# Slot attention, experts and a gelu FFN on one core: five gelu buffer pairs, a lag of three units, the first stream loaded alone, new orders on four engines

### Which function is being tuned?

```python
for _ in range(3):                                   # layer 0, slots = layernorm(x)
    q = rmsnorm(slots, slot_norm_w) @ Wq.T
    attn = softmax(einsum("bkd,bmd->bkm", q, k) * D ** -0.5, axis=-2)
    attn = attn / (attn.sum(-1, keepdims=True) + 1e-6)
    slots = gru_cell(attn @ v, slots, wih, whh, bih, bhh)
x = x + tanh(g_xattn[0]) * slots
x = x + tanh(g_ffn[0]) * top2_of_8_experts(layernorm(x))
x = x + tanh(g_xattn[1]) * attention(layernorm(x), ctx, ctx)
...                                                  # layer 1 FFN, xf = layernorm(x)
h = gelu(einsum("td,edh->eth", xf, W1) + b1)         # 8 experts, 512 hidden
expert_out = einsum("eth,ehd->etd", h, W2) + b2
x = x + tanh(g_ffn[1]) * einsum("etd,te->td", expert_out, top2_weights(xf @ Wr + br))
```

### Which lines change?

It makes a fifth pair hh, hl; the early weights wih, whh, wq0 and wk0 lose their own tiles and lie in the tile late, which is used later, so the load of wo1 into it waits for the three products that read them. LAG goes from 2 to 3. The first half of x is loaded as two streams of 128 KB (one for each of sequences 0 and 1) in place of one of 256 KB, and the first statistics and roots are made for each. WARM goes from 9 to 8, and a warm-up product moves into slot_query_keys. The lists of calls of GpSimd, ScalarE, VectorE and TensorE are new. No other function changes.

```diff
-        wq0 = sb("wq0", [P, D])
-        wk0 = sb("wk0", [P, D])
-        wih = sb("wih", [P, G3, D])
-        whh = sb("whh", [P, G3, D])
...
-        NH = 4
+        NH = 5
...
+        wih, whh = (late[:, a, 0:G3 * D].rearrange("p (g d) -> p g d", d=D) for a in range(2))
+        wq0, wk0 = (late[:, a, G3 * D:HW] for a in range(2))
...
-        LAG = 2
-        WARM = 9
+        LAG = 3
+        WARM = 8
...
+        def part(s):
+            return min(s, 2)
+        def part_tiles(p):
+            return half_tiles(1) if p == 2 else tiles(p)
...
             def halves(h):
-                sp.dma_start(x_tok[:, half_tiles(h), :], x_v[:, half_tiles(h), :]).then_inc(ld_x[h], 16)
+                for p in ((2,) if h else (0, 1)):
+                    sp.dma_start(x_tok[:, part_tiles(p), :], x_v[:, part_tiles(p), :]).then_inc(ld_x[p], 16)
...
+            sp.wait_ge(wihT_ps, 1)
+            sp.wait_ge(whhT_ps, 1)
+            sp.wait_ge(mq_ps, 1)
             sp.dma_start(wo1, a1_Wo.rearrange("(n p) d -> p n d", p=DH)).then_inc(ld_wo, 16)
...
-            def first_rstd(h):
-                pool.wait_ge(ln0_var, 2 * h + 2)
+            def first_rstd(p):
+                pool.wait_ge(ln0_var, 2 * p + 2)
...
-            first_rstd(0); context_rstd(0); first_slot_rstd(0); first_rstd(1); center_tokens(1); context_rstd(1)
+            first_rstd(0); first_slot_rstd(0); first_rstd(1); first_slot_rstd(1); context_rstd(0); center_tokens(0)
...
-            update_gate(2, 3); candidate(2, 3); update_gate(3, 3); candidate(3, 3)
-            for n in range(0, 4):
+            norm_high(1, 3); attn_keys(2); update_columns(3, 3); gelu(0); gelu(1); reset_gate(3, 3); router_tanh(0)
+            gelu(2); update_gate(3, 3); norm_high(2, 1); candidate(3, 3)
+            for n in range(3, 6):
...
-            def first_stats(h):
-                dve.wait_ge(ld_x[h], 16)
-                for t in range(HT * h, HT * h + HT):
+            def first_stats(p):
+                each = range(part_tiles(p).start, part_tiles(p).stop)
+                dve.wait_ge(ld_x[p], 16)
+                for t in each:
...
                 pe.matmul(PS[:, 5, 0:D], wk0[:, :], wq0[:, :], start=True, stop=True).then_inc(mq_ps, 1)
+                warm_up(1)
...
-            update_gates(2, 3); candidate(2, 3); update_gates(3, 3); norm_columns(0, 3); norm_columns(1, 3)
-            candidate(3, 3); up(0); router(0); up(1); slot_tokens(2); up(2); attn_keys(2); slot_tokens(3); down(0)
+            norm_columns(0, 3); norm_columns(1, 3); slot_tokens(2); attn_keys(2); update_columns(3, 3); up(0)
+            router(0); up(1); attn_values(2); router_tokens(0); update_gates(3, 3); up(2); up(3); norm_columns(2, 1)
+            candidate(3, 3); down(0); up(4); down(1); route_logits(2); slot_tokens(3); attn_keys(3); experts(2, 0, 0)
...
-            sum_tokens(1); down(62); down_half(0); down_half(1); last_tokens(0, 1); last_tokens(1, 1)
+            down(59); up(63); down(60); down(61); sum_tokens(1); down(62); down_half(0); down_half(1)
+            last_tokens(0, 1); last_tokens(1, 1)
```

More of the change, by code:

```diff
@@ L748, in _ @@
[L748 to L752, removed]
@@ new lines, in _ @@
+            update_columns(1, 1); hidden(2, 1); attn_key_weights(); update_gate(0, 1); candidate(0, 1)
+            reset_gate(1, 1); rstd_rows(2, 1); squares(0, 2); update_gate(1, 1); first_slots(3); candidate(1, 1)
+            hidden(0, 2); squares(1, 2); rstd_rows(0, 2); gate_high(); hidden(3, 1); exps(2, 1); exps(0, 2)
+            hidden(1, 2); rstd_rows(3, 1); slot_values(0, 2); rstd_rows(1, 2); slot_values(2, 1); exps(3, 1)
+            exps(1, 2); slot_values(1, 2); update_columns(0, 2); slot_values(3, 1); update_columns(2, 1)
@@ new lines, in _ @@
+            reset_gate(0, 2); update_columns(1, 2); update_gate(0, 2); candidate(0, 2); reset_gate(2, 1)
+            reset_gate(1, 2); gates(); squares(0, 3); update_gate(2, 1); update_columns(3, 1); update_gate(1, 2)
+            candidate(1, 2); hidden(0, 3); candidate(2, 1); reset_gate(3, 1); rstd_rows(0, 3); squares(1, 3)
+            squares(2, 2); hidden(1, 3); exps(0, 3); update_gate(3, 1); slot_values(0, 3); candidate(3, 1)
+            rstd_rows(1, 3); squares(3, 2); hidden(2, 2); rstd_rows(2, 2); update_columns(0, 3); hidden(3, 2)
@@ new lines, in _ @@
+            exps(1, 3); reset_gate(0, 3); slot_values(1, 3); update_gate(0, 3); candidate(0, 3); exps(2, 2)
+            rstd_rows(3, 2); slot_values(2, 2); update_columns(1, 3); exps(3, 2); folded_values(); reset_gate(1, 3)
+            slot_values(3, 2); update_columns(2, 2); update_gate(1, 3); candidate(1, 3); attn_keys(0); norm_high(0, 1)
+            attn_keys(1); update_columns(3, 2); norm_high(1, 1); reset_gate(2, 2); update_gate(2, 2); candidate(2, 2)
+            route_tanh(0); reset_gate(3, 2); route_tanh(1); squares(2, 3); scale_experts(0, 0); hidden(2, 3)
@@ new lines, in _ @@
+            update_gate(3, 2); scale_experts(1, 0); candidate(3, 2); scale_experts(0, 1); rstd_rows(2, 3)
+            scale_experts(1, 1); exps(2, 3); slot_values(2, 3); squares(3, 3); hidden(3, 3); normalise(0, 2)
+            query_columns(0); normalise(1, 2); update_columns(2, 3); query_columns(1); attn_exps(0); reset_gate(2, 3)
+            rstd_rows(3, 3); weight_columns(0); attn_exps(1); update_gate(2, 3); weight_columns(1); exps(3, 3)
+            candidate(2, 3); slot_values(3, 3); normalise(0, 3); load_gelu(); normalise(1, 3); norm_high(0, 3)
@@ L774, in _ @@
-            for n in range(13, 16):
+            attn_keys(3); gelu(6); route_tanh(2); norm_high(3, 1); gelu(7); scale_experts(2, 0); route_tanh(3)
+            for n in range(8, 11):
                 gelu(n)
-            normalise(2, 2); gelu(16); query_columns(2); gelu(17); normalise(3, 2); query_columns(3); gelu(18)
-            gelu(19); attn_exps(2); attn_exps(3); gelu(20); weight_columns(3); gelu(21); gelu(22); weight_columns(2)
-            for n in range(23, 27):
+            scale_experts(3, 0); scale_experts(2, 1); gelu(11); scale_experts(3, 1)
@@ L779, in _ @@
+            for n in range(12, 16):
                 gelu(n)
-            normalise(3, 3); gelu(27); normalise(2, 3); norm_high(3, 3); gelu(28); norm_high(2, 3)
-            for n in range(29, 32):
+            normalise(3, 2); gelu(16); gelu(17); query_columns(3); gelu(18); normalise(2, 2); query_columns(2)
+            gelu(19); gelu(20); attn_exps(2); attn_exps(3); gelu(21); weight_columns(2); gelu(22); weight_columns(3)
+            for n in range(23, 28):
+                gelu(n)
+            normalise(3, 3); normalise(2, 3); gelu(28); norm_high(2, 3); norm_high(3, 3)
@@ L782, in _ @@
+            for n in range(29, 33):
                 gelu(n)
             router_tanh(1)
-            for n in range(32, 63):
+            for n in range(33, 63):
                 gelu(n)
@@ L1168, in _ @@
-            gate_output(3); gelu_low(17); attn_max(2); attn_max(3); gelu_low(18); gelu_low(19); gate_output(4)
-            for n in range(20, 23):
-                gelu_low(n)
-            add_attention(3); norm_stats(3, 3); gelu_low(23); add_attention(2); norm_offset(3, 3); gelu_low(24)
-            norm_stats(2, 3); gelu_low(25); norm_offset(2, 3); normalise_odd(3, 3); normalise_odd(2, 3); gelu_low(26)
-            gate_output(5); gelu_low(27); norm_low(3, 3); norm_low(2, 3); gelu_low(28); gelu_low(29); router_bias(1)
@@ L1174, in _ @@
-            gelu_low(30); router_top(1); gelu_low(31); router_gates(1); gelu_low(32); gelu_low(33); gate_columns(1)
-            gate_output(6); gelu_low(34); gate_output(7)
-            for n in range(35, 38):
+            first_stats(0); first_stats(1); vec_a_(); first_norm(0); query_keys(); gate_biases(); first_norm(1)
+            context_ms(0); first_stats(2); scale_scores(0, 1); context_norm(0); row_inverse(0, 1); context_ms(1)
+            scale_scores(1, 1); first_norm(2); scale_updates(0, 1); row_inverse(1, 1); value_gates_low()
@@ new lines, in _ @@
+            update_low(0, 1); scale_updates(1, 1); first_norm(3); query_columns(); reset_state(0, 1); update_low(1, 1)
+            candidate(0, 1); attn_bias(); keep_slots(0, 1); new_part(0, 1); new_slots(0, 1); reset_state(1, 1)
+            candidate(1, 1); mean_squares(0, 2); keep_slots(1, 1); new_part(1, 1); new_slots(1, 1); scale_scores(2, 1)
+            scale_scores(0, 2); mean_squares(1, 2); context_norm(1); row_inverse(2, 1); row_inverse(0, 2)
+            scale_scores(3, 1); scale_scores(1, 2); scale_updates(0, 2); row_inverse(1, 2); scale_updates(2, 1)
@@ new lines, in _ @@
+            update_low(0, 2); row_inverse(3, 1); scale_updates(1, 2); update_low(2, 1); reset_state(0, 2)
+            candidate(0, 2); update_low(1, 2); keep_slots(0, 2); new_part(0, 2); scale_updates(3, 1); new_slots(0, 2)
+            reset_state(2, 1); reset_state(1, 2); candidate(2, 1); candidate(1, 2); mean_squares(0, 3)
```

(130 more changed lines are left out.)

133 lines of the change are left out of this document (41 added, 92 removed).

### What does the profiler show before the change?

The page is one execution under the profiler, slowest core; times in us unless marked ns, Lnnn a source line. Parts: engine busy times, 40 slices in busy tenths (PEclk is TensorE's granted clock), DMA queues, the critical chain, the costliest instruction groups (busy, mean ns, idle before and its releaser), DMA issues.

```text
span 211.4 us, 3700 instructions
## 1 busy us (share of the span) xinstructions
PE 201.4 (95%) x1101; PEld 167.2 (79%) x1101; DVE 165.9 (78%) x545; ACT 168.0 (79%) x406; POOL 93.9 (44%) x140
## 2 busy tenths in 40 slices
PE   8999999999999988969999999969999999999993
PEld 8687888998999767857888888758877888888882
DVE  2657867988899998789698998837878768776874
ACT  3697996887874878788658999898988788999990
POOL 4655899989995783110035853971230300000000
PEclk9999999999999999999999999999999999999999
DMA  4786420132240000000005200300000422410001
GB/s 129 200 188 197 113 74 0 54 93 82 78 139 10 2 0 5 0 0 3 0 31 194 83 0 0 99 0 3 0 0 0 131 71 79 125 48 2 0 3 50
DMA packets 15353, 12.07 MB, mean 57 GB/s; under 512 B 1694, under 2 KB 12246, under 8 KB 15334
## 3 DMA queue, kind: packets, MB, share of 16 engines
q1 hardware_dynamic: 15334, 11.84, 19.2%
HBM read 11.28 MB, written 0.56 MB: 56 GB/s over the span
## 4 chain that ended last, share of the span: by engine, by line
PE 80%; DVE 9%; ACT 6%; issue 3%; ACTq 0%; DVEq 0%
PE PS L1497 19%; PE PS L1202 9%; PE PS L1204 8%; PE PS L1203 8%; PE PS L1328 5%; PE PS L1303 4%; PE PS L1197 4%; PE PS L1288 2%; PE PS L1320 2%; PE PS L1321 2%; PE PS L1209 2%; PE PS L1440 2%; PE PS L1338 2%; PE PS L1340 1%; PE PS L1339 1%
## 5 line engine op out<-in xcount | busy, mean ns | idle before, releaser
L1073 DVE TENSOR_TENSOR hl<-c_tok,hh 128x512 fp32r<-128x512 f32 x63 | 44.8, 713 | 16.5 <-ACT c_tok L732 15.6
L729 ACT ACTIVATE hh<-PS,vec 128x512 fp32r<-128x512 f32 x63 | 43.6, 692 | 10.5 <-PE PS L1204 6.3
L732 ACT ACTIVATE c_tok<-PS,vec 128x512 f32<-128x512 f32 x63 | 43.3, 688 | 0.0
L1202 PE MATMUL PS<-xh,w1h 128*128 128x512 f32 x64 | 26.0, 407 | 2.5 <-ACT c_tok L732 1.8
L498 POOL TENSOR_TENSOR rs<-ve,neg_half 128x2 f32<-128x2 f32 x12 | 10.3, 859 | 36.4 <-DVE ve L949 36.2
L1204 PE MATMUL PS<-xh,w1l 128*128 128x512 f32 x64 | 25.2, 394 | 0.0
L1203 PE MATMUL PS<-xl,w1h 128*128 128x512 f32 x64 | 25.1, 393 | 0.0
L1497 PE MATMUL PS<-hh,w2h 128*128 128x512 f32 x60 | 24.6, 410 | 0.0
L1497 PE MATMUL PS<-hh,w2l 128*128 128x512 f32 x60 | 23.9, 398 | 0.0
L1497 PE MATMUL PS<-hl,w2h 128*128 128x512 f32 x60 | 23.7, 394 | 0.0
L1202 PEld LDWEIGHTS PS<-xh,w1h 128*128 128x128 f32 x64 | 12.0, 188 | 5.4 <-ACT c_tok L732 2.0
(11 more groups left out here) (261 smaller groups left out, 550.8 us busy)
## 6 DMA issues: line engine op xcount, KB each, us to landing
wbc<-gates_dram SPq DMA_DIRECT2D x16, 256.0 KB, 3.5
w1r<-in_L_ffn_W SPq DMA_DIRECT2D x8, 256.0 KB, 2.7
w2r<-in_L_ffn_W SPq DMA_DIRECT2D x8, 256.0 KB, 2.8
x_tok<-in_x SPq DMA_DIRECT2D x2, 256.0 KB, 3.4
c_tok<-in_ctx SPq DMA_DIRECT2D x2, 256.0 KB, 3.7
late<-in_L_xattn_Wo SPq DMA_DIRECT2D x1, 512.0 KB, 6.0
wbc<-in_L_ffn_We SPq DMA_DIRECT2D x1, 512.0 KB, 6.1
out_x<-pn_tok SPq DMA_DIRECT2D x1, 256.0 KB, 3.9
```

What stands on the lines that cost most here:

```text
L729: act.activation(hh[n % NH][:, :], up_bank(n), ACT.Gelu, bias=b)
L732: act.activation(hx[n % 2], up_bank(n), ACT.Gelu, bias=b).then_inc(gelu_ready, 1)
L1073: dve.tensor_tensor(hl[n % NH][:, :], hx[n % 2], hh[n % NH][:, :].bitcast(f32), ALU.subtract).then_inc(hl_ready, 1)
L1202: pe.matmul(bank, xhi, whi, start=True, stop=False)
```

### What were the times without the change?

| what | value |
|---|---|
| median of three runs | 213.15 us (213.02 to 213.46) |
| profiled execution, its own time | 213.29 us |
| span in its trace | 211.4 us |
| TensorE busy | 201.4 us (95%) |
| VectorE, ScalarE busy | 165.9 us, 168.0 us |
| GpSimd busy | 93.9 us |
| chain that ended last, by engine | PE 80%, DVE 9%, ACT 6%, issue 3% |
| clock granted to TensorE | full in all slices |

### Faster or slower?

Change in run time: +0.95%.

The changed kernel takes 215.37 us (214.43 to 215.51, four runs) against 213.09 us for the kernel before: a ratio of 1.0095, 95% interval 1.0068 to 1.0122. It is slower, by 2.28 us between the medians. The profiled execution took 215.31 us, of which the span in its trace is 213.1 us. A run more than 1.5% above the fastest of its kernel counts as slow: medians and ranges here are of all runs, and the ratios leave out the two slow ones, 219.64 us in the first experiment and 219.38 us in the third.

A forecast was written before the change was run, and what follows sets the result against it. TensorE was taken to bound the kernel almost everywhere. Gains of 1.2 us before up(0), 0.6 at the end and 0.3 from the first stream summed to 2.1 us, or 211.05; predicted 211.0 us, range 209.0 to 213.4.

The forecast's parts named there:

- up(0) was to start 1.2 us sooner: Way into the FFN: reset gate, one candidate input and some ordering leave the path to up(0), about 1.2 us.
- the tail of sequence 3: update_gates(3,3) and candidate(3,3), put behind the start of up(0) so that they fall among FFN work.
- The end was to give 0.6 us: End of FFN: one more 0.70 us down behind up(63), in TensorE's wait for the last gelu; 0.6 counted.
- The first stream was to give 0.3 us: Start: first stream loads by itself and its statistics finish sooner, though TensorE has work there anyway; 0.3 us.
- The counter-case named in the forecast: Inside the FFN: sequence 3's moved tail arrives late, TensorE stalls 1.8 us, only 0.6 gain kept: 214.35 us; slower 0.21.
- lag and buffer pairs: Steady FFN: a third unit of lag or fifth pair of buffers buys nothing, as no wait is left.
- The stall behind the attention exponentials: Stall of 1.8 us stays: up is held by two unchanged PSUM banks and TensorE takes instructions in order.

The follow-up runs named there:

- the first experiment: Changed kernel with all four engines' lists as before from 57.5 us to the sum of sequence 1's experts: 217.74 us, ratio 1.017.
- the third: Changed kernel with the order and lag of two of the kernel before from gelu(12) to the end, five pairs kept: 216.10 us, ratio 1.0142.

### Why was the prediction wrong?

The change was forecast to save 2.1 us and it cost 2.28 us in the medians (213.09 to 215.37). **Main cause:** the new order of calls behind the first 57.5 us. With the order and lag of the kernel before from there to the end, and everything else as changed, the kernel took 213.54 us, so that order holds 1.83 us of the loss. In the traces the way of sequence 1 through its experts is 0.86 us longer, the attention behind it 0.78 us and the FFN's first twelve units 0.48 us; 0.27 us comes back just ahead of up(0), the FFN's first product. A further 0.39 us lies outside the recorded span, and some 0.35 of that comes with the new start alone.

**The step that failed: up(0) was to start 1.2 us sooner; it starts 1.25 us later (95.17 to 96.42).** The forecast looked at the last four microseconds ahead of up(0) and counted the tail of sequence 3 (a reset gate of 0.34 us, a candidate input of 0.42 us) as taken off its path. Those items did leave, but that was worth 0.27 us and not 1.2: from VectorE's add of the attention to sequence 1 to up(0) it took 5.00 us and takes 4.73, the same in all five traces with the new calls there. VectorE's rows, before and after:

```profile
90.17 0.61 DVE L1035 SCALAR_TENSOR_TENSOR x_tok<-PS,row_inv,x_tok 128x128 f32<-128x128 f32 x2
```

```profile
91.69 0.61 DVE L1048 SCALAR_TENSOR_TENSOR x_tok<-PS,row_inv,x_tok 128x128 f32<-128x128 f32 x2
```

From ScalarE's last normalising step (93.10 us before, 94.35 after) to up(0) it is 2.07 us in both. In place of the tail TensorE now waits for VectorE, which has two steps of sequence 2 ahead of the normalised tokens of sequence 0:

```profile
94.37 0.95 PE L1212 MATMUL PS<-ident,tok 128*128 128x128 f32 x4 [0.82 <-DVE tok L973]
```

And what up(0) waits for is decided earlier, in a stretch that the forecast did not compare: both sequences of the first half must pass norm, routing, experts and attention. In the kernel before sequence 0 runs ahead; in the new order it comes late. ScalarE's scaling of expert products shows it, four groups in each timeline: first the kernel before, in the order sequence 0, 0, 1, 1:

```profile
69.26 1.13 ACT L693 ACTIVATE E<-PS,gw 128x128 f32<-128x128 f32 x4
72.36 1.14 ACT L693 ACTIVATE zz<-PS,gw 128x128 f32<-128x128 f32 x4 [0.56 <-PE PS L1204]
73.68 1.16 ACT L693 ACTIVATE E<-PS,gw 128x128 f32<-128x128 f32 x4
77.04 1.14 ACT L693 ACTIVATE zz<-PS,gw 128x128 f32<-128x128 f32 x4 [0.37 <-POOL pv L515]
```

then the kernel after, in the order 0, 1, 0, 1:

```profile
72.42 1.15 ACT L703 ACTIVATE E<-PS,gw 128x128 f32<-128x128 f32 x4 [0.24 <-issue]
74.15 1.18 ACT L703 ACTIVATE E<-PS,gw 128x128 f32<-128x128 f32 x4
75.55 1.21 ACT L703 ACTIVATE zz<-PS,gw 128x128 f32<-128x128 f32 x4
77.77 1.14 ACT L703 ACTIVATE zz<-PS,gw 128x128 f32<-128x128 f32 x4 [0.73 <-PE PS L1219]
```

Sequence 0 is some 3.2 us later in both its groups, and the last group, sequence 1's, 0.73 us later. That last group waited for TensorE, not for sequence 0: four score products of sequence 2 now stand ahead of sequence 1's last expert products. TensorE in the kernel before, then after:

```profile
76.01 0.47 PE L1202 MATMUL PS<-we0h,xh 128*128 128x512 f32 x1
```

```profile
75.94 1.03 PE L1319 MATMUL PS<-slots,kqT 128*128 128x256 f32 x4
76.62 0.58 PE L1217 MATMUL PS<-we0h,xh 128*128 128x512 f32 x1
```

From the last group to the sum of sequence 1's experts it is 2.66 us before and 2.67 after, so nothing more is lost there. Sequence 0's delay tells behind it: TensorE's score products of its attention start 4.0 us later (79.84 to 83.86 us).

How firmly this is shown: from the slots of sequence 1 to the sum of its experts the three traces with the new calls there (the changed kernel, the one with the FFN's old order, and the kernel before with the new order between 57.5 us and up(0) alone) have 15.55, 15.63 and 15.55 us; four with the old order there have 14.69, 14.68, 14.69 and 14.69. But 0.9 us is not the price of the order, since the new order can also bring sequence 1's slots sooner behind those of sequence 0. Over the whole way, from the slots of sequence 0 to up(0), the kernel before with the new order there alone took 38.46 us against 37.75: 0.71 us. The changed kernel took 39.03; the other 0.57 us is about what a VectorE instruction held for 1.28 us in its profiled run (told in the last section) took between the slots of the two sequences, 7.50 us against 6.94. An estimate of what repeats is therefore 0.71 us ahead of up(0), 0.38 in the FFN (0.48 less 0.10 behind up(12)) and 0.39 outside the span, 1.5 us in all; the fastest run of the changed kernel, 214.43 us, is 1.34 above the median before. The rest differs between runs: a hold of this kind in the profiled run, a fallen mean clock in two others. Which call costs what is read from the timelines; no run moved these calls alone.

**Moving the tail of sequence 3 into the FFN was counted as free.** It isn't: ahead of up(0) TensorE had waits of 0.6 and 0.8 us among and behind these products, while in the FFN it has none, as the forecast itself said. Nine of the products stand from 96.91 to 97.97 us in the kernel before with the new order ahead of up(0) alone, which is 1.06 us; slot_tokens(2) and attn_keys(2) went ahead of up(0) in exchange. From up(0) to up(12) it was 26.42 us, and is 26.90 to 26.93 in the four traces with the new calls there: 0.48 us, which was not taken apart further.

**The end was to give 0.6 us; it gives 0.1.** The forecast read a step of 0.70 us through ScalarE in the chain as a gap of TensorE. It was only the route of the chain: TensorE had down products and transposes until the last gelu. From up(12) to the last add it is 86.62 us before and 86.52 after. From the start of up(63) to the last add it took 4.51 us and takes 5.10, so the down of 0.70 us that now stands behind up(63) lengthens the end by nearly as much as it shortens the way there.

**The first stream was to give 0.3 us; it gives none inside the span.** Its first transposes do start 2.06 us sooner (9.10 to 7.02), but by the end of its third iteration sequence 0 is 0.03 us ahead; that the lists of the other streams take it back is likely and not shown. The kernel with the new start alone is 0.46 us slower than the kernel before. About 0.35 us of that lies outside the span (2.11 to 2.30 us in its ten runs, 1.80 to 1.97 in 20 of the kernel before); why was not tried.

**The counter-case named in the forecast** (the tail of sequence 3 arriving late, one stall of 1.8 us, 214.35) had the side right and the mechanism wrong: TensorE does stand 2.0 us more in one place, but ahead of up(0), and there no product of TensorE is on the chain that ended last (from 71.1 to 83.5 us). With one VectorE call moved, so that this wait goes, TensorE stood 3.0 us at its next wait and the kernel took 217.69 us.

**What held:** lag and buffer pairs do next to nothing in the steady FFN. From up(12) to the last add it takes 86.52 us with a lag of three, and 86.61 with the lag and order of before from the thirteenth gelu on, five pairs kept; the kernel before has 86.62. The stall behind the attention exponentials stayed, 1.9 us for 1.8.

Kernels that mix old and new lists, or move one call, had medians of 216.1 to 218.0 us, above both: the seams between the lists and the clock took more than the stretch in question gave, so their totals measure no stretch; the landmarks in their traces do.

### What carries over to other kernels?

Follow the path to the point that releases the bound engine back to where its streams meet, and compare who goes first there; the last few microseconds ahead of it show only what is easy to see. Work of the bound engine is free only where it waits anyway: moved from such a place into a saturated stretch it costs time there. A wait taken away where the chain runs through other engines can give way to a longer one, and a step of the chain through another engine is no gap: look at the bound engine's own timeline before counting it.

### What did the runs show of the hardware?

**The clock can fall behind a stretch in which TensorE waits.** Six more kernels were run, one of them the changed kernel with all lists behind 57.5 us as before, the other five with new lists there in part or with one call moved. In the traces of all five a stretch at a granted clock of 0.50 (the lower level, 1.2 GHz) stands behind a thin one, in which TensorE was busy for 1.42 to 1.48 of 3.40 us, 1.84 of 4.00 or 2.39 of 5.40. Two such rows of the changed kernel with the FFN's old order and lag from the thirteenth unit on, columns as busy time of PE, PEld, DVE, ACT and POOL, then the clock:

```profile
75.80:79.20 3.40, 1.42 (x7) 0.89 (x6) 3.30 (x15) 2.54 (x10) 2.38 (x5) 1.00 0.03 5
79.30:82.60 3.30, 3.30 (x13) 2.84 (x12) 2.36 (x13) 1.75 (x5) 1.86 (x3) 0.50 0.01 2
```

The traces of the kernel before and of the changed kernel have none ahead of their last two microseconds. But two of the changed kernel's four runs show a mean clock of 0.989, and 15 of the 20 runs of those five kernels one of 0.992 or less; of 20 runs of the kernel before and ten of the one with only the new start none is under 0.995. So an order that thins out TensorE's work can pay a second time, in some runs. The Trainium skill ("TensorE: Matmul & The Clock Gate", What's actually happening) says that the clock is gated by how busy the engine lately was, and these rows agree, as the falls stand behind stretches with little work. But little work alone does not decide it: in the profiled run of the changed kernel TensorE was busy 1.47 of 3.40 us from 76.2 us and 1.48 of 3.40 from 142.2, as little as ahead of some of the falls, and the clock stayed at 1.00. What decides is not shown.

**Two columns on VectorE took 1.28 us.** In the profiled run of the kernel after, a tensor_scalar of 128x2 began at 59.83 us, just behind the start of a tensor_tensor of GpSimd, and ended with it; VectorE's row, then GpSimd's:

```profile
59.83 1.28 DVE L962 TENSOR_SCALAR ve<-mv 128x2 f32<-128x2 f32 x1
```

```profile
59.82 1.27 POOL L485 TENSOR_TENSOR w1l<-w1r,w1h 128x512 fp32r<-128x512 f32 x1
```

In the kernel with the FFN's old order, whose lists are the same there, it began 0.01 us ahead of GpSimd's and took 0.17:

```profile
59.68 0.17 DVE L953 TENSOR_SCALAR ve<-mv 128x2 f32<-128x2 f32 x1
```

```profile
59.69 1.30 POOL L485 TENSOR_TENSOR w1l<-w1r,w1h 128x512 fp32r<-128x512 f32 x1
```

From the slots of sequence 0 to those of sequence 1 that run took 6.76 us, the changed kernel's 7.50. The Trainium skill ("GPSIMD Engine Reference", 1. Specifications) says that GpSimd shares its SBUF interfaces with VectorE and that some VectorE instructions contend with it; this pair agrees. In the kernel before an instruction of this kind began at 59.12, 76.77 and 125.69 us under a GpSimd tensor_tensor and ended within 0.03 us of it; it took 0.17 us where none ran. The fastest run of the changed kernel, 214.43 us with a span of 212.2, would fit one without the long hold, but it has no trace.
